# Second attention of a vision tower: part of the root moved to VectorE, a shorter gather lead, the class output turned by TensorE, and a weight sum moved to the expert stage

## The chip, the cores and the metric

The kernel runs on one core of a Trainium2 chip. The metric is the device time of one execution in microseconds. Engines are called TensorE (PE in the profile; PEld is its weight load), VectorE (DVE), ScalarE (ACT), GpSimd (POOL) and SyncE (SP). Loads and stores run on 16 DMA engines that SyncE, ScalarE and GpSimd feed.

## What is computed

64 images of 64 patches are turned into tokens of 128 numbers, two class tokens are put ahead of each image (66 tokens an image, 4224 in all, 33 tiles of 128), and four layers follow. The third is the one that is changed; the second gives its input and the fourth uses `wd_sum`:

```python
h = h + _L0_attn_ref(_layernorm(h), ...)        # first attention, 8 heads
h = h + _L0_ffn_ref(_layernorm(h), ...)         # 8 experts, 2 for each token
h = h + _L1_attn_ref(_layernorm(h), w_qkv)      # second attention, one head of 128
h = h + _L1_ffn_ref(_layernorm(h), ...)         # 64 splines, one for each token

def _L1_attn_ref(x, w_qkv):
    q, k, v = jnp.split(jnp.einsum('bnd,de->bne', x, w_qkv), 3, axis=-1)
    w = jax.nn.softmax(jnp.einsum('bqd,bkd->bqk', q, k) * 128 ** -0.5, axis=-1)
    return jnp.einsum('bqk,bkd->bqd', w, v)

# in _L1_ffn_ref: a token's spline is chosen by signs of its numbers and of
tile_sigs = jnp.sign(Wd.mean(axis=1))           # Wd: 64 x 128 x 128
```

## The kernel before

The residual stream `resid` stays on the chip as 33 tiles of 128 tokens; tile 32 (`PTILES`) holds the class tokens. The stages `patch_attention`, `experts`, `attention` and `splines` follow one another, each in a block of its own: a block begins when all engines have ended the one before.

**experts, main part.** 40 blocks of 256 slots. GpSimd gathers the tokens of a block by two indirect DMAs (`gather`, L1004) into a ring of four; TensorE transposes them (`turn`, L1087), computes two hidden layers of 256 (`hidden`, L1097 and L1099) and the output (`outputs`, L1109); ScalarE copies and applies the gate; VectorE copies the expert's weights (`copy_weights`, L1021, behind a register load), forms the activation (`activated`, L1029) and takes the output out of PSUM (`take_y`, L1038), which SyncE stores in `picked_y`. TensorE turns block b + 2 and computes the hidden layer of b + 1 before the output of b.

**attention.** 16 groups of 4 images, two tiles each. A unit is the tiles of one group; unit 0 is the class tile, unit u the tiles of group u - 1.
- GpSimd: `gather(u)` fetches the experts' output for the unit by four indirect DMAs (two for unit 0) into a ring of three, and `norm_scale(u)` computes 1/sqrt(variance + eps) of the unit's tiles in six dependent operations of two columns (`rsqrt_steps`, L83 to L89: add eps, power -0.5, and one Newton step in four). Order: gathers 0, 1, the constant, gather 2, then for each u root u and gather u + 3.
- VectorE: `add_picked(u)` adds the gathered rows with their weights (L1251) and makes the unit's mean and variance (L1256 to L1261); `normalise_group(g)` (L1264) waits for the root; `shift(g)` and `divide(g)` are the softmax around ScalarE's exponential. `group(g)` runs `normalise_group(g+2)`, `shift(g+1)`, `add_picked(g+4)`, `divide(g+1)`, the sum of the splines' down weights for 4 of 64 splines (L1299), then adds the attention's output to `resid` (L1302) and makes its statistics (L98). So the normalisation of group 2 stands at the head of group 0.
- TensorE: for each group projections, transposed probabilities, scores, `turn_x(g+2)` and the outputs. For each image there is one matmul for the 64 patch rows (L1421) and one for the two class rows (L1423), the latter with the two columns of probabilities as stationary and the 128 of the values as moving operand.
- ScalarE copies out of PSUM. The class output, 2 rows of 512 numbers a group, goes to `o_cls` (L1359).
- SyncE loads the projection weights (L1200) and 4 MB of down weights `wd` (L1201) at the head, and at the end moves the class output by two DMAs (L1204) into the rows of the class tile, `o_cls_rows`, which VectorE adds (L1322).

## Time and profile before

| | us |
|---|---|
| median of 3 timed runs (1188.67 to 1189.87) | 1189.22 |
| the profiled execution | 1192.03 |
| its span, from the first to the last instruction | 1189.9 |
| experts, main part: first gather to the last output | 447.6 to 571.0 |
| second attention: first instruction to the last statistics | 573.2 to 730.1 |

| busy, share of the span | PE | PEld | DVE | ACT | POOL |
|---|---|---|---|---|---|
| | 71% | 56% | 59% | 40% | 51% |

Times of rows are microseconds from the start of the span. A row of the order of time has its start, its duration, engine, line, operation, the tiles it writes and reads, their shapes, and how many instructions are merged in it; the brackets give the engine's idle time before it and what ended that. Shares over the whole span mix stages with different limits, so a stretch is read by itself. The granted clock of TensorE is given as a share of 2.4 GHz; its two levels are 1.00 and 0.50, and a mean between them is a mixture in time.

### The profile page before, as it was taken

The page shows a single profiled execution, that of the slowest core. Times are in us where ns is not written, and L with a number is a line of the kernel's source. Part 1 is how long each engine was busy: PE and PEld are TensorE (multiplying, and loading weights), DVE is VectorE, ACT ScalarE, POOL GpSimd, SP SyncE. Part 2 cuts the span into 40 slices and gives each one's busy share as a digit, 9 for nine tenths or more (in the row PEclk, how much of TensorE's full clock was granted, in tenths as well). Part 3 has the DMA queues.
Part 4 walks back from the last instruction along what each step waited for, and adds up shares of the span by engine and source line. Part 5 has one row for each costly group of instructions (what it writes and reads, how often), then busy time and mean ns, then how long its engine had stood idle before and what let it go on. Part 6 is the DMA issues. An engine that isn't in the chain of part 4 may idle for free. (4 is left out here: it accounts for less than half of the span.)

```text
span 1189.9 us, 26717 instructions
## 1 busy us (share of the span) xinstructions
PE 845.7 (71%) x8367; PEld 664.9 (56%) x8367; DVE 704.3 (59%) x1599; ACT 471.3 (40%) x1032; POOL 612.0 (51%) x925
## 2 busy tenths in 40 slices
PE   5999999999865637999178893424367767776750
PEld 5777777777744526999155551211255555555540
DVE  1575565656545484666257785777266666566652
ACT  0333333333332223444033332520165666666651
POOL 2677677777763057775577741600414443444321
PEclk9999899999965557999668886555555555555555
DMA  7432333323202302345511100100488888888865
GB/s 258 164 119 93 111 121 121 120 93 115 77 1 92 106 1 67 92 98 84 196 34 33 33 16 2 49 25 0 104 199 200 211 212 209 202 208 207 203 154 156
DMA packets 94032, 136.46 MB, mean 115 GB/s; under 512 B 12560, under 2 KB 80704, under 8 KB 85152
## 3 DMA queue, kind: packets, MB, share of 16 engines
q1 hardware_dynamic: 69840, 78.13, 21.2%
q10 hardware_dynamic: 15248, 39.52, 13.9%
q0 software_dynamic: 8896, 18.24, 6.5%
q8 instruction: 21, 0.34, 0.1%
q14 instruction: 27, 0.22, 0.1%
HBM read 117.56 MB, written 18.22 MB: 114 GB/s over the span
## 5 line engine op out<-in xcount | busy, mean ns | idle before, releaser
L500 PE MATMUL pa_tokens<-pa_w_patch,pa_x 128*128 128x128 f32 x1216 | 173.1, 287 | 13.1 <-DMA pa_x<-in_x_tail 13.1
L500 PEld LDWEIGHTS pa_tokens<-pa_w_patch,pa_x 128*128 128x128 f32 x1216 | 149.9, 195 | 27.0 <-issue 22.5
L2023 POOL DMA_INDIRECT y_rows<-bl_y,sp_to_row x66 | 66.5, 1007 | 174.3 <-ACTq L2146 160.2
L2119 ACT COPY bl_table<-tables 128x768 bf16 x132 | 99.9, 828 | 47.9 <-PE bl_ps_looked_up L2240 27.0
L282 POOL TENSOR_TENSOR tables<-pa_tables_parts,unit_mask 128x256 bf16 (+1 forms) x192 | 114.9, 628 | 4.4 <-POOL pa_tables_parts L277 4.4
L1004 POOL DMA_INDIRECT ex_xring<-xn_rows,ex_from_row x80 | 85.5, 1068 | 28.6 <-issue 23.8
L265 POOL TENSOR_TENSOR pa_probs<-pa_probs,pa_rsum 66x528 f32<-66x528 f32 x64 | 68.7, 1074 | 54.4 <-DVE pa_rsum L386 54.3
L2230 PE MATMUL bl_ps_y<-bl_wu,bl_hsT 128*64 128x128 f32 x264 | 37.0, 434 | 77.9 <-ACT bl_hsT L2133 77.9
L2069 DVE TENSOR_REDUCE bl_looked<-bl_ps_looked_up 128x128 f32<-128x384 f32 x132 | 72.8, 555 | 26.9 <-PE bl_ps_looked_up L2240 25.8
L1223 POOL DMA_INDIRECT at_got<-picked_y,dest_row x66 | 69.2, 1049 | 35.3 <-issue 18.3
L2063 DVE TENSOR_SCALAR bl_hot<-bl_cells,bl_grid 128x2048 bf16<-128x2048 bf16 x66 | 46.7, 750 | 59.5 <-DMA bl_cells<-cells 59.5
L2240 PEld LDWEIGHTS bl_ps_looked_up<-bl_table,bl_hot 128*64 128x64 bf16 x2112 | 61.3, 155 | 35.7 <-issue 21.4
L2007 POOL DMA_INDIRECT bl_x<-xn_rows,sp_from_row x66 | 64.4, 976 | 29.5 <-issue 19.1
L2240 PE MATMUL bl_ps_looked_up<-bl_table,bl_hot 128*64 128x48 bf16 x2112 | 69.2, 229 | 13.9 <-DVE bl_hot L2063 13.9
L456 ACT ACTIVATE pa_probs<-pa_probs 66x528 f32<-66x528 f32 x64 | 41.2, 643 | 89.0 <-DVE pa_probs L379 89.0
L2213 PE MATMUL bl_ps_h<-bl_xT,bl_wd 128*128 128x64 f32 x264 | 64.9, 428 | 9.5 <-DMA bl_wd<-in_spline_wd 8.9
L2213 PEld LDWEIGHTS bl_ps_h<-bl_xT,bl_wd 128*128 128x128 f32 x264 | 58.8, 328 | 20.3 <-issue 18.1
L2230 PEld LDWEIGHTS bl_ps_y<-bl_wu,bl_hsT 128*64 128x64 f32 x264 | 23.8, 218 | 82.0 <-ACT bl_hsT L2133 61.6
L460 ACT COPY pa_probsT<-pa_m 66x528 f32<-66x528 f32 x64 | 37.7, 590 | 71.5 <-PE pa_m L543 71.5
L378 DVE TENSOR_REDUCE pa_top<-pa_scores 66x8 f32<-66x528 f32 x64 | 44.8, 700 | 26.2 <-PE pa_scores L532 24.5
L2143 ACT ACTIVATE bl_y<-bl_ps_y,bl_wu 64x128 f32<-64x128 f32 x132 | 47.8, 362 | 30.7 <-PE bl_ps_y L2230 28.3
L543 PE MATMUL pa_m<-ident,pa_probs 66*66 66x66 f32 x512 | 44.1, 234 | 13.9 <-issue 12.5
(353 smaller groups left out, 1982.6 us busy)
## 6 DMA issues: line engine op xcount, KB each, us to landing
pa_x<-in_x SPq DMA_DIRECT2D x32, 1152.0 KB, 5.0
bl_cells<-cells ACTq DMA_DIRECT2D x33, 1024.0 KB, 7.7
bl_wu<-in_spline_wu SPq DMA_DIRECT2D x132, 65.0 KB
bl_wd<-in_spline_wd SPq DMA_DIRECT2D x132, 64.0 KB
picked_y<-ex_yring SPq DMA_DIRECT2D x40, 128.0 KB, 2.9
at_wd<-in_wd_sums SPq DMA_DIRECT2D x1, 4096.0 KB, 13.6
ex_w_all<-in_expert_w SPq DMA_DIRECT2D x1, 3600.0 KB, 13.2
xn_rows<-ex_xn SPq DMA_DIRECT2D x3, 704.0 KB, 7.0
```

The lines of the kernel that those rows point to most:

```text
L265: pool.tensor_tensor(probs[i][0:SEQ], probs[i][0:SEQ], rsum[0:SEQ, i, :, None].to_broadcast([SEQ, HEADS, SEQ]), ALU.mult).then_inc(s_p, 1)
L282: ch.mark(pool.tensor_tensor(tables[:, ds(g * EACH + k, 1), :, n, :, :].rearrange("p o q c u -> p (o q) c u"), parts[:, n, k * 2 * QS:(k + ...
L500: mm = nc.tensor.matmul(ps_tok[:, t * D:(t + 1) * D], x_patch[t][:, c, :], w_patch[:, c, :], start=(c == 0), stop=(c == PC - 1))
L1004: pool.indirect_dma_start(out=x[z][:, h, :], out_offset=None, in_=xn_rows, in_offset=bass.IndirectOffsetOnAxis(ap=from_row[:, c:c + 1], ax ...
L1223: pool.indirect_dma_start(out=got[z][:, k, n, :], out_offset=None, in_=picked_y, in_offset=bass.IndirectOffsetOnAxis(ap=dest_u[:, k, t:t + ...
L2007: pool.indirect_dma_start(out=x[z][:, pair, :], out_offset=None, in_=xn_rows, in_offset=bass.IndirectOffsetOnAxis(ap=from_row[:, c:c + 1], ...
L2023: pool.indirect_dma_start(out=y_rows, out_offset=bass.IndirectOffsetOnAxis(ap=to_row[:, c:c + 1], axis=0), in_=y[z][:, pair, :], in_offset ...
L2069: ch.mark(dve.tensor_reduce(looked[:, pair, :, :, half * HALF:(half + 1) * HALF].rearrange("p c u q -> p q (c u)"), ps_l[:, pair, half, 0: ...
L2119: nc.scalar.copy(table[b][z][:].rearrange("p q n c -> p (q n c)"), tables[:, ts[b]].rearrange("p q n c u -> p (q n c u)")).then_inc(s_tab, 1)
L2213: mm = nc.tensor.matmul(ps_h[:, now], wd[b][z][:], xT[z][:, now], start=True, stop=True)
L2230: mm = nc.tensor.matmul(ps_y[rows(b), b // 2 * D:(b // 2 + 1) * D], hsT[z][:, b // 2, rows(b)], wu[b][z][:, 0:P], start=True, stop=True)
L2240: mm = nc.tensor.matmul(ps_l[rows(b), b // 2, half, q * LOOK:(q + 1) * LOOK], hot[:, half * HALF + q, b * BLOCK:(b + 1) * BLOCK], table[b] ...
```

## The change

Five things, all in `experts` and `attention`:
- The root. GpSimd keeps only the power (`roots`); VectorE adds eps behind the statistics (`veps`, and it now waits for both means before) and does the four operations of the Newton step (`refine`) ahead of each normalisation.
- The gathers run two units ahead of the root and no longer three; the ring stays at three. The constant is set before the first gather.
- `add_picked(3)` moves from ahead of `shift(0)` to behind `divide(0)`.
- The class output: operands are swapped, so that PSUM holds it with the 128 numbers on the partitions and 8 columns a group. ScalarE collects 128 columns in `oT_cls`, and at the end TensorE transposes them into PSUM, from where VectorE adds. The two DMAs go.
- The down weights are loaded at the head of the experts' main part, and VectorE sums them there, 2 splines behind each of the last 32 blocks, in place of 4 splines in each group of the attention.

```diff
@@ experts
+            wd = sb("ex_wd", [P, SPLINES, P])
+            EACH = SPLINES // (EBLOCKS // 5 * 4)
@@ experts, sync
+                sp.dma_start(wd[:], a["wd_sums"]).then_inc(s_wd, 16)
                 for b in range(EBLOCKS):
@@ experts, vector
+                def sum_wd(b):
+                    n = b - EBLOCKS // 5
+                    if n >= 0:
+                        now = slice(n * EACH, (n + 1) * EACH)
+                        dve.wait_ge(s_wd, 16)
+                        dve.tensor_reduce(wd_sum[:, now], wd[:, now, :], AX_X, ALU.add).then_inc(s_sums, 1)
...
                     take_y(b)
+                    sum_wd(b)
+                dve.wait_ge(s_sums, SPLINES // EACH)
@@ attention, sync
             sp.dma_start(w_qkv[:], a["w_qkv"]).then_inc(s_w, 16)
-            sp.dma_start(wd[:], a["wd_sums"]).then_inc(s_wd, 16)
-            sp.wait_ge(s_c, GROUPS + 1)
-            for c in range(CLS):
-                sp.dma_start(o_cls_rows[c::CLS, :], o_cls[c:c + 1, :, :]).then_inc(s_rows, 16)
@@ attention, gpsimd
-            def norm_scale(u):
+            def roots(u):
                 pool.wait_ge(s_stats, u + 1)
-                rsqrt_steps(pool, ch, mv[:, :, 1], minus_half[:], veps[:], newton[:], rstd[:]).then_inc(s_rstd, 1)
-
+                pool.tensor_tensor(newton[:], veps[:], minus_half[:], ALU.pow).then_inc(s_root, 1)
+
+            pool.memset(minus_half[:], -0.5).then_inc(s_const, 1)
             gather(0)
             gather(1)
-            pool.memset(minus_half[:], -0.5).then_inc(s_const, 1)
             pool.wait_ge(s_const, 1)
-            gather(2)
             for u in range(GROUPS + 1):
-                norm_scale(u)
-                if u + 3 <= GROUPS:
-                    gather(u + 3)
+                roots(u)
+                if u + 2 <= GROUPS:
+                    gather(u + 2)
@@ attention, vector
-                for n in range(GT - 1):
+                for n in range(GT):
                     ch.mark(dve.bn_aggr(mv[:, n, :], unit_stats[:, n, :]))
                 ch.sync()
-                dve.bn_aggr(mv[:, GT - 1, :], unit_stats[:, GT - 1, :]).then_inc(s_stats, 1)
+                dve.tensor_scalar(veps[:], mv[:, :, 1], EPS, None, ALU.add).then_inc(s_stats, 1)
+
+            def refine(u):
+
+                dve.wait_ge(s_root, u + 1)
+                ch.step(dve.tensor_tensor(rstd[:], newton[:], newton[:], ALU.mult))
+                ch.step(dve.tensor_tensor(rstd[:], rstd[:], veps[:], ALU.mult))
+                ch.step(dve.tensor_scalar(rstd[:], rstd[:], -0.5, 1.5, ALU.mult, ALU.add))
+                ch.step(dve.tensor_tensor(rstd[:], rstd[:], newton[:], ALU.mult))
...
             def normalise_group(g):
-                dve.wait_ge(s_rstd, g + 2)
+                refine(g + 1)
...
-                now = slice(g * EACH, (g + 1) * EACH)
-                ch.mark(dve.tensor_reduce(wd_sum[:, now], wd[:, now, :], AX_X, ALU.add))
...
             normalise_group(1)
-            add_picked(3)
             shift(0)
             divide(0)
-            dve.wait_ge(s_wd, 16)
+            add_picked(3)
             for g in range(GROUPS):
                 group(g)
-            dve.wait_ge(s_rows, 16 * CLS)
-            ch.step(dve.tensor_tensor(resid[:, PTILES, :], resid[:, PTILES, :], o_cls_rows[:], ALU.add))
+            dve.wait_ge(s_rows, 1)
+            ch.step(dve.tensor_tensor(resid[:, PTILES, :], resid[:, PTILES, :], ps_c[:, 0:P], ALU.add))
@@ attention, scalar
-                nc.scalar.copy(o_cls[0:CLS, g * GROUP:(g + 1) * GROUP, :],
-                               ps_c[0:CLS, :].rearrange("p (i d) -> p i d", i=GROUP)).then_inc(s_c, 1)
+                nc.scalar.copy(oT_cls[:, g * GROUP:(g + 1) * GROUP, :],
+                               ps_c[:, 0:GROUP * CLS].rearrange("p (i c) -> p i c", i=GROUP)).then_inc(s_c, 1)
@@ attention, tensor
-                    mm = nc.tensor.matmul(ps_c[0:CLS, i * D:(i + 1) * D], probsT[0:SEQ, i, 0:CLS], values,
+                    mm = nc.tensor.matmul(ps_c[:, i * CLS:(i + 1) * CLS], values, probsT[0:SEQ, i, 0:CLS],
                                           start=True, stop=True)
...
+            pe.wait_ge(s_c, GROUPS + 1)
+            nc.tensor.transpose(ps_c[:, 0:P], oT_cls[:].rearrange("p i c -> p (i c)"), ident[:]).then_inc(s_rows, 1)
```

## Rows read from the trace of the kernel before

**Rows 1.** Stretches: length, busy us of the five engines, granted clock, DMA share, GB/s.
```profile
467.00:477.00 10.00, 10.00 (x66) 9.28 (x66) 6.55 (x15) 4.54 (x11) 7.63 (x8) 1.00 0.33 88
...
647.00:657.00 10.00, 10.00 (x65) 7.16 (x64) 6.71 (x22) 4.71 (x13) 7.94 (x15) 0.81 0.14 36
...
707.00:717.00 10.00, 9.70 (x74) 6.68 (x74) 7.01 (x23) 4.72 (x13) 1.70 (x6) 1.00 0.00 0
```

**Rows 2.** Waits of the second attention: who waited for whom, total, times, longest.
```profile
DVE at_xs L1264 <- POOL at_rstd L89: 27.1, 15, 5.0
...
POOL at_veps L83 <- DVE at_mv L1261: 9.1, 2, 5.2
...
DVE resid L1322 <- DMA at_o_cls_rows<-at_o_cls: 3.7, 1, 3.7
```

**Rows 3.** Order of time, GpSimd in one unit of the attention.
```profile
639.83 0.22 POOL L83 TENSOR_SCALAR at_veps<-at_mv 128x2 f32<-128x2 f32 x1
...
640.14 0.72 POOL L84 TENSOR_TENSOR at_rstd<-at_veps,at_minus_half 128x2 f32<-128x2 f32 x1
...
642.29 1.14 POOL L1223 DMA_INDIRECT at_got<-picked_y,dest_row  x1 [0.22 <-issue]
...
647.63 0.22 POOL L83 TENSOR_SCALAR at_veps<-at_mv 128x2 f32<-128x2 f32 x1
```

**Rows 4.** Order of time, VectorE and TensorE in groups 0, 12 and 13.
```profile
610.81 0.76 DVE L1264 TENSOR_SCALAR at_xs<-resid,at_mv,at_rstd 128x128 f32<-128x128 f32 x2 [2.21 <-POOL at_rstd L89]
...
704.11 0.72 DVE L1264 TENSOR_SCALAR at_xs<-resid,at_mv,at_rstd 128x128 f32<-128x128 f32 x2
...
708.66 0.67 DVE L1299 TENSOR_REDUCE wd_sum<-at_wd 128x4 f32<-128x512 f32 x1
...
710.21 0.72 DVE L1264 TENSOR_SCALAR at_xs<-resid,at_mv,at_rstd 128x128 f32<-128x128 f32 x2
...
711.06 0.44 PE L1379 MATMUL at_ps_x<-ident,at_xs 128*128 128x128 f32 x2 [0.30 <-DVE at_xs L1264]
```

**Rows 5.** Order of time, VectorE, two dependent small steps of the splines.
```profile
735.60 0.20 DVE L642 TENSOR_TENSOR sp_t<-sp_t,sp_veps 128x33 f32<-128x33 f32 x1
735.83 0.18 DVE L643 TENSOR_SCALAR sp_t<-sp_t 128x33 f32<-128x33 f32 x1
```

**Rows 6.** Order of time, TensorE: router (half clock), then class output of an image.
```profile
391.24 1.36 PEld L933 LDWEIGHTS ex_ps_logits<-ex_router,ex_xTs 128*128 128x128 f32 x6 [0.40 <-ACT ex_xTs L908]
...
700.51 0.38 PE L1423 MATMUL at_ps_cls<-at_v,at_probsT 66*2 66x128 f32 x2
...
700.82 0.43 PE L1421 MATMUL at_ps_o<-at_v,at_probsT 66*64 66x128 f32 x2
```

**Rows 7.** Start of the attention: the load (size, time to landing), then order of time.
```profile
at_wd<-in_wd_sums SPq DMA_DIRECT2D x1, 4096.0 KB, 13.6
...
573.64 0.42 SPq L1201 DMA_DIRECT2D at_wd<-in_wd_sums  x1
573.88 0.94 POOL L1223 DMA_INDIRECT at_got<-picked_y,dest_row  x1 [16.72 <-POOLq L955]
...
584.27 0.74 DVE L1251 SCALAR_TENSOR_TENSOR resid<-at_got,pick_w,resid 128x128 f32<-128x128 f32 x2 [13.30 <-DMA at_got<-picked_y,dest_row]
```

**Rows 8.** Order of time, start of the experts' main part, and two late blocks.
```profile
447.63 1.22 POOL L1004 DMA_INDIRECT ex_xring<-xn_rows,ex_from_row  x1 [4.54 <-POOLq L694]
...
451.67 0.94 POOL L1004 DMA_INDIRECT ex_xring<-xn_rows,ex_from_row  x1 [0.30 <-issue]
...
454.18 0.69 PE L1087 MATMUL ex_ps_xb<-ident,ex_xring 128*128 128x128 f32 x2 [1.88 <-DMA ex_xring<-xn_rows,ex_from_row]
...
561.24 0.42 DVE L1038 TENSOR_TENSOR ex_yring<-ex_ps_y,ex_wring 128x256 f32<-128x256 f32 x1 [0.24 <-PE ex_ps_y L1109]
...
564.08 0.42 DVE L1038 TENSOR_TENSOR ex_yring<-ex_ps_y,ex_wring 128x256 f32<-128x256 f32 x1 [0.24 <-PE ex_ps_y L1109]
...
564.90 0.63 DVE L1021 COPY ex_wring<-ex_w_all 128x900 f32 x1 [0.40 <-DVE ex_yring L1038]
```

More of the change, by code:

```diff
@@ L672, in norm_statistics, with experts @@
                                     op0=ALU.mult, op1=ALU.add)
-def experts(nc, resid, ident, a, s_turns, stats, routed, picks):
+def experts(nc, resid, ident, a, s_turns, stats, wd_sum, routed, picks):
     xn_rows, picked_y = routed
@@ L983, in experts @@
             s_ye = sem("ex_y_ready")
+            s_wd = sem("ex_wd_loaded")
+            s_sums = sem("ex_wd_sums_ready")
             s_sent = [sem(f"ex_y_stored{z}") for z in range(RINGS)]
@@ L1122, in _, with attention @@
                     outputs(b)
-def attention(nc, resid, ident, a, s_turns, stats, wd_sum, routed, picks):
+def attention(nc, resid, ident, a, s_turns, stats, routed, picks):
     with ExitStack() as ctx:
@@ L1160, in attention @@
         probsT = sb("at_probsT", [P, GROUP, SEQ])
[L1161 to L1162 removed]
+        oT_cls = sb("at_oT_cls", [P, IMAGES, CLS])
         s_w = sem("at_weights")
[L1165 removed]
         s_dve = sem("at_dve_chain")
[L1167 removed]
         s_got = [sem(f"at_got_loaded{z}") for z in range(RINGS)]
@@ L1170, in attention @@
         s_const = sem("at_constants")
-        s_rstd = sem("at_rstd_ready")
+        s_root = sem("at_roots_ready")
         s_xs = sem("at_xs_ready")
@@ L1188, in attention @@
         s_h = sem("at_o_taken")
-        s_c = sem("at_o_cls_taken")
-        s_rows = sem("at_o_cls_rows_moved")
+        s_c = sem("at_oT_cls_taken")
+        s_rows = sem("at_o_cls_in_psum")
         def images(ps, rows=P):
@@ L1308, in _ @@
             add_picked(0)
-            dve.wait_ge(s_rstd, 1)
+            refine(0)
             normalise(0, PTILES).then_inc(s_xs, 1)
@@ L2309, in build @@
                      *(mid.enter_context(nc.sbuf_tensor(f"pick_w{k}", [P, TILES], F32)) for k in range(PICKS)))
-            experts(nc, resid, ident, a, s_turns, stats, routed, picks)
-            attention(nc, resid, ident, a, s_turns, stats, wd_sum, routed, picks)
+            experts(nc, resid, ident, a, s_turns, stats, wd_sum, routed, picks)
+            attention(nc, resid, ident, a, s_turns, stats, routed, picks)
         splines(nc, resid, ident, a, scratch, out, tables, s_turns, stats, wd_sum)
```

7 lines of the change are left out of this document (removed).

## The prediction

> **What bounds the kernel now.** I read the view of cores first (one core, nothing to set apart), then the table of stretches, then the waits of the second attention, and last the order of time. The stages follow one another, each behind a barrier, so the edit is worth what the two stages that it touches give back.
>
> In the experts TensorE is busy for all 10 us of a stretch at the full granted clock [rows 1]: that stage is TensorE's, from the moment its first block is there. The second attention (573 to 730 us) is not. Its longest wait of the vector side is for `at_rstd`, 27.1 us in 15 times, and GpSimd in turn waits for VectorE only twice, both times after its last gather [rows 2]. So GpSimd sets the pace. One of its units lasts 7.80 us (639.83 to 647.63) [rows 3]: 2.46 us for the six operations of the root (639.83 to 642.29) and 5.34 us for four gathers. The groups of VectorE follow: its normalisation comes at 610.81 in group 0 and at 710.21 in group 13, 99.4 us for 13 groups, 7.65 us each. Only where the gathers have run out (704.11 to 710.21) does a group last 6.10 us, and then VectorE does not wait for the root [rows 4]. TensorE has the full clock (1.00, that is 2.4 GHz) in the stretch of 707 to 717 and a mean of 0.81 at 647 to 657, in the part that GpSimd paces [rows 1].
>
> **The change, part by part.**
>
> GpSimd, per unit. Of six operations the power alone stays: 0.72 us, and I allow 0.3 us for the waits ahead of it and behind it. 5.34 + 0.72 + 0.3 = 6.36 us instead of 7.80 [rows 3].
>
> VectorE, per group. Removed: the sum of the down weights, 0.67 us by its record at 708.66 [rows 4]; the next instruction starts a little before a record ends, so I count 0.6. Added: four small dependent operations (`refine`) and one more ahead of them (`veps`, behind a wait for the second mean). The trace has such a chain on 33 columns: from one start to the next 0.23 us [rows 5]. Five of them are 1.15 us; I take 1.05 for two columns (from 0.9 to 1.15). Group: 6.10 - 0.6 + 1.05 = 6.55 us. That is more than GpSimd's 6.36, so VectorE becomes the bound, at 6.6 us. `refine` waits for the root; queued behind it are the normalisation, and with it TensorE's `turn_x`. The root needs 0.9 us after the unit's statistics, while VectorE still has the division, the addition and two statistics to do (over 2 us), so the wait should be empty.
>
> One unit less ahead. Gather u+2 is issued behind root u and is wanted more than a group later; its four DMAs land some 3 us after the last issue where no large load runs (454.18 is 2.5 us after the issue at 451.67 [rows 8]). VectorE asks for it 1.4 us into the next group, some 2.5 us after it has landed by my times. Cost nil; if that margin went, each missing microsecond would stand in the group.
>
> Class output. The small matmul now has the 128 columns of the values as stationary and 2 moving. The pair takes 0.31 us now (700.51 to 700.82) [rows 6]. The nearest row with 128 stationary and few (8) moving columns is the router's: six pairs of load and matmul in 1.36 us at the half clock, 0.23 us each, so some 0.11 us at the full one, or 0.23 for two [rows 6]; with the gap of about 0.1 us at each change of shape 0.33. So from -0.1 to +0.1 us for each image, at most 0.4 us per group on TensorE, which has about 0.7 us to spare in a group of 6.6 us (5.8 us of work: 6.10 less the 0.30 it idles there [rows 4]). I take nil. The Trainium skill (TensorE: Matmul & The Clock Gate, LDWEIGHTS) gives a load as its columns over 1.2 GHz, whatever the clock, 107 ns; this row's 230 ns at the half clock is twice that, as fp32 goes in two loads. By that rule the pair would not shrink with the clock below 0.21 us, and the sum would stay as it is.
>
> Start of the attention. The 4 MB load goes away from here. Now the first gathers, issued from 573.88 on, are used only at 584.27 [rows 7]. Counted from the first GpSimd instruction, afterwards: six gathers at 0.94 + 0.30 us, as the row at 451.67 has them [rows 8], 1.25 each with rounding (7.6 with the constant), root 0 (8.4), then a unit every 4 x 1.25 + 1.0 = 6.0, so root 2 at 20.3; refine and normalise group 1 (21.7); transpose and scores at the half clock (23.7); shift, exponential, divide (26.3); `add_picked(3)`, now behind them, 2.4 (28.7); root 3 and refine (30.4), and the normalisation of group 0 starts. Now that is 610.81 - 573.88 = 36.9. Gain 6.5 us (4 to 8).
>
> Steady part: 13 x (7.65 - 6.6) = 13.6 us gained; from that 1.5 us for the first groups, in which TensorE still has the half clock.
>
> End. VectorE waits 3.7 us for two small DMAs of the class rows [rows 2]; a ScalarE copy of 8 columns and one transpose take their place, and run beside the addition and the statistics that VectorE has to do there anyway. Gain 3.7 (3 to 4). ScalarE's copy of each group, of 8 columns instead of 512, gets shorter; no row shows ScalarE as what the group waits for, so I take nil.
>
> Experts. The load of 4 MB takes 13.6 us [rows 7] and stood in the way of the gathers: the attention's first data came 10.6 us after its issue (573.64 to 584.27) [rows 7]. Now it is issued at the head of the experts' main part, at about 447.4: GpSimd's first gather stands at 447.63 [rows 8], and the load stood 0.24 us ahead of GpSimd's first in the attention. TensorE's second transposition stands at 454.18 and everything behind it is TensorE's own work [rows 8]. With the load ahead, the second block's rows come between 10.6 and 13.6 us after 447.4, 458.0 to 461.0: taken 459.4, a delay of 5.2 us (3.7 to 6.7). Nothing takes it back, as TensorE has no idle time later. The 32 sums of two rows, at most 0.4 us each by half of the 0.67 us row, lie between taking one output and copying the next weights. VectorE has 0.24 us idle before the one and 0.40 before the other, and the period is TensorE's, 564.08 - 561.24 = 2.84 us, read where VectorE takes each output [rows 8]. What is pushed (copy, first activation) is needed by TensorE about 1 us later. Cost nil; if the cover is gone, up to 0.67 each.
>
> **Sum**, against the profiled execution (1192.03 us, of which the span is 1189.9): +5.2 - 6.5 - 13.6 + 1.5 - 3.7 = -17.1, so 1174.9. The three timed runs have their median 2.8 us lower; set off from 1189.22 it is **1172.1 us**. A measurement of this kernel can tell about 0.2% (2.4 us) from no change.
>
> **The rivals.**
> - *The clock keeps falling (0.18).* For: the granted clock has a mean of 0.81 in the paced part [rows 1], and TensorE's 5.8 us of work at the full clock are 5.8 / 0.81 = 7.2 us at that mix. Against: in the last groups, with only 0.3 us idle each, it stays at 1.00. A group of 7.2 instead of 6.6: 13 x 0.6 = 7.8 us more, 1179.9.
> - *GpSimd stays the bound (0.08).* The gathers take 0.94 us when VectorE rests and 5.34 us for four with their gaps when it works [rows 3, 7]. If the denser VectorE stretches each by another 0.15 us, a unit lasts 6.95: 13 x 0.35 = 4.6 more, 1176.7. The Trainium skill (GPSIMD Engine Reference, Key points) says that GpSimd contends with VectorE instructions that have two SBUF inputs, and three of the four in `refine` are such; it gives no price.
> - *The load is hidden in the experts (0.08).* If the first rows slip past it, 5.2 us come back: 1166.9. Against: they did not in the attention [rows 7].
> - *Attention gives its start and its end only (0.06).* If root and refinement wait on one another so that a group still takes 7.65 us: 1172.1 + 12.1 (13.6 less the 1.5) = 1184.2. The change would then not do what it says.
> - *Slower: the sums bind the experts (0.05).* If a sum costs as much on two rows as on four (0.67 us) and all of it stands in VectorE's chain, 32 x 0.67 = 21.4 us come on top: 1193.5. It decides once VectorE's block, about 2.0 us of work and its 0.40 us of loading the register, passes TensorE's 2.84.
>
> **How the numbers follow.** The forecast has 0.55. Its own range is 1167 to 1177 (experts +-1.5, start -1.5 to +2.5, VectorE's five operations -2 to +1.3, TensorE up to +3). With the first two rivals and the early one within, 8 times in 10 give 1164 to 1181. Slower: 0.05. Within 0.2% (1186.8 to 1191.6): 0.03, from cases where two rivals meet. Faster: 0.92.
>
> **What would show it.** In the attention: groups 6.6 us apart at the normalisation; no GpSimd operation but gather and power; idle time of VectorE before `refine` near nil, of GpSimd before its power small but in nearly every unit; the first normalisation of group 0 about 30 us after GpSimd's first instruction; the last addition right behind the statistics. In the experts: the first hidden layer some 5 us later, the period still 2.84 us, each sum about 0.4 us. It would be wrong if the granted clock stays near 0.8 in the attention, if the period in the experts grows, or if VectorE waits for `at_got` in the steady part.

## The result and the profile after

The changed kernel takes 1185.48 us in the median (1181.57 to 1187.30), beside 1194.9 us (1188.67 to 1197.29) for the kernel before on the same chip: ratio 0.9925, interval 0.9907 to 0.9944. It is faster by some 9 us, or 0.75%. Forecast were 17, from 1189.22 to 1172.1; 1185.48 lies outside the range of 1164 to 1181. The forecast set off from the median of three executions of the kernel before; the twelve of the comparison have a median 5.7 us higher. The profiled execution took 1183.22 us (span 1181.3), 8.81 less than that of before.

The stretches again (length, busy us of TensorE, its loads, VectorE, ScalarE and GpSimd, granted clock, DMA share, GB/s), at the same times as in [rows 1]:

```profile
467.00:477.00 10.00, 10.00 (x66) 9.30 (x66) 6.67 (x14) 4.42 (x11) 7.11 (x8) 1.00 0.33 90
647.00:657.00 10.00, 10.00 (x60) 8.07 (x59) 8.39 (x34) 3.48 (x12) 4.75 (x6) 0.83 0.12 32
707.00:717.00 10.00, 9.28 (x54) 7.44 (x54) 3.75 (x12) 3.03 (x9) 0.00 (x0) 0.74 0.00 1
```

GpSimd has gone from 7.94 to 4.75 us of 10 in the paced part, VectorE from 6.71 to 8.39. In the last stretch the clock is 0.74 where before it was 1.00. The waits of the attention (who waited for whom: total, times, longest), against [rows 2]:

```profile
POOL at_newton L1233 <- DVE at_veps L1264: 25.6, 13, 5.6
...
DVE at_top L1291 <- PE at_ps_scores L1407: 17.6, 12, 3.2
...
DVE at_rstd L1269 <- POOL at_newton L1233: 7.7, 4, 2.5
DVE resid L1311 <- PE at_ps_cls L1431: 6.9, 4, 4.6
```

The same wait for the scores in the kernel before:

```profile
DVE at_top L1280 <- PE at_ps_scores L1399: 6.5, 5, 1.6
```

The two engines have changed places, as forecast: GpSimd now waits for VectorE in 13 units, VectorE for the root only 4 times. But VectorE waits 12 times and 17.6 us for TensorE's scores, where it waited 5 times and 6.5 us before, and that was not in the forecast. The order of time, GpSimd in one unit and the root's way to VectorE, against [rows 3, 4]:

```profile
637.70 0.94 POOL L1227 DMA_INDIRECT at_got<-picked_y,dest_row  x1 [0.30 <-issue]
...
640.63 0.72 POOL L1233 TENSOR_TENSOR at_newton<-at_veps,at_minus_half 128x2 f32<-128x2 f32 x1 [0.73 <-DVE at_veps L1264]
```
```profile
640.37 0.17 DVE L1264 TENSOR_SCALAR at_veps<-at_mv 128x2 f32<-128x2 f32 x1
...
642.42 0.14 DVE L1269 TENSOR_TENSOR at_rstd<-at_newton 128x2 f32<-128x2 f32 x1
642.60 0.16 DVE L1270 TENSOR_TENSOR at_rstd<-at_rstd,at_veps 128x2 f32<-128x2 f32 x1
642.79 0.17 DVE L1271 TENSOR_SCALAR at_rstd<-at_rstd 128x2 f32<-128x2 f32 x1
643.00 0.16 DVE L1272 TENSOR_TENSOR at_rstd<-at_rstd,at_newton 128x2 f32<-128x2 f32 x1
643.19 0.73 DVE L1275 TENSOR_SCALAR at_xs<-resid,at_mv,at_rstd 128x128 f32<-128x128 f32 x2
```

The refinement is 0.77 us (642.42 to 643.19). Now the groups, normalisation to normalisation. Three of them and all 13, in the columns of the stretches above:

```profile
636.80:643.19 6.39, 5.53 (x23) 3.96 (x24) 5.83 (x23) 1.81 (x6) 4.56 (x6) 0.76 0.15 41
643.19:652.02 8.83, 8.83 (x51) 7.50 (x50) 5.89 (x23) 2.96 (x9) 4.55 (x6) 0.69 0.12 30
622.44:629.62 7.18, 7.18 (x43) 5.73 (x42) 5.89 (x23) 2.67 (x8) 5.16 (x6) 0.74 0.15 38
605.80:701.36 95.56, 91.32 (x527) 72.35 (x528) 76.40 (x299) 33.05 (x102) 58.01 (x61) 0.77 0.13 33
```

Where TensorE has slack, a group is VectorE's: 6.39 us. Three of the 13 groups are of this kind (6.36 to 6.40 us). In six, the second and third rows among them, part of the work is at the half clock (1.2 GHz; means of 0.69 to 0.74), TensorE is busy from end to end, and the group is 7.18 to 8.83 us. Three more have a clock of 0.97 or 0.98 and still take 7.18 to 7.56 us with TensorE idle for only 0.25 us, more of its work falling in them (59 to 62 records against 23 or 24 in the groups of 6.4 us). The first, at 0.51, takes 7.93. The mean is 7.35 us, and the granted clock 0.77 over the 13, where before it was 0.83:

```profile
610.81:710.21 99.40, 89.50 (x540) 56.97 (x541) 75.47 (x248) 37.14 (x103) 70.26 (x122) 0.83 0.11 30
```

This row is the kernel before. Last the experts, against [rows 8]; the second transposition is the one at 457.13:

```profile
443.38 0.34 SPq L994 DMA_DIRECT2D ex_wd<-in_wd_sums  x1
444.16 1.21 POOL L1010 DMA_INDIRECT ex_xring<-xn_rows,ex_from_row  x1 [4.54 <-POOLq L694]
...
455.37 0.69 PE L1102 MATMUL ex_ps_xb<-ident,ex_xring 128*128 128x128 f32 x2 [13.97 <-DMA ex_xring<-xn_rows,ex_from_row]
...
457.13 0.69 PE L1102 MATMUL ex_ps_xb<-ident,ex_xring 128*128 128x128 f32 x2 [1.07 <-DMA ex_xring<-xn_rows,ex_from_row]
```

It stands 12.97 us behind the first gather; before it was 6.55 (454.18 - 447.63). The first part of the program, in which nothing was changed, ends at another time in each execution: the experts' first gather lay between 441.8 and 448.4 us in the traces of this study. So every stage is counted below from the end of the one before. Each number is the difference of two starts in one trace. "Experts" goes from the first gather to the last output taken by VectorE, "start" from there to the normalisation of group 0, "13 groups" to that of group 13, "last" to the last addition of the attention output, "class" to the statistics of the class tile.

| kernel | experts | start | 13 groups | last | class | clock in the 13 | ratio |
|---|---|---|---|---|---|---|---|
| before | 122.91 | 40.27 | 99.40 | 14.45 | 5.10 | .83 | 1 |
| changed | 129.34 | 32.30 | 95.56 | 18.92 | 1.27 | .77 | .9925 |
| before, class turned | 123.10 | 40.27 | 97.95 | 19.19 | 1.27 | .77 | .9995 |
| before, root only | 122.29 | 37.56 | 102.73 | 16.76 | 5.16 | .80 | .9992 |
| before, sums only | 129.49 | 40.23 | 101.31 | 16.08 | 5.10 | .83 | 1.0029 |
| changed, class in rows | 129.35 | 32.38 | 92.07 | 17.35 | 5.09 | .85 | .9937 |
| the same, 66 weight columns | 128.65 | 32.05 | 91.82 | 14.98 | 5.10 | .88 | .9934 |
| changed, class with 66 moving | 128.78 | 32.16 | 97.65 | 16.74 | 1.28 | .78 | .9953 |
| changed, load split | 124.91 | 32.06 | 96.95 | 15.36 | 1.27 | .75 | .9904 |
| changed, no refinement | 129.70 | 30.40 | 90.22 | 16.65 | 1.28 | .81 | .9867 |
| changed, refinement earlier | 128.76 | 32.05 | 96.85 | 17.17 | 1.27 | .76 | .9912 |
| rows and split load | 124.34 | 32.30 | 91.78 | 17.49 | 5.12 | .85 | .9845 |
| mixed class, split, earlier | 124.96 | 32.32 | 91.38 | 13.96 | 1.61 | .88 | .9815 |
| the same, TensorE kept busy | 124.51 | 32.55 | 92.99 | 14.42 | 1.60 | .86 | .9810 |

Changed against before, of the profiled pair: experts +6.43, start -7.97, groups -3.84, last +4.47, class -3.83, together -4.74; the unchanged parts ahead (-3.47) and behind (some -0.4) make the rest of the 8.6 us between the spans. So the stages of this pair show 4.7 us of gain, and the medians 9.4. One execution of each kernel was traced, and stages with the same instructions differ between traces (the last part takes 15.36 us with the split load and 18.92 in the changed kernel), so what the difference between 4.7 and 9.4 consists of is not settled.

### The profile page after: what moved, and what is told of

Same layout as the page of the kernel before. It is cut to its first block and busy times, and to the rows that moved or that the text cites. A ratio compares the mean times of both kernels' runs of the same rounds, so it can differ in the third digit from the quotient of the medians.

```text
span 1181.3 us, 26701 instructions
## 1 busy us (share of the span) xinstructions
PE 849.7 (72%) x8368; PEld 683.6 (58%) x8368; DVE 715.3 (61%) x1700; ACT 466.6 (39%) x1032; POOL 590.5 (50%) x840
## 5 line engine op out<-in xcount | busy, mean ns | idle before, releaser
L1010 POOL DMA_INDIRECT ex_xring<-xn_rows,ex_from_row x80 | 81.4, 1018 | 37.5 <-PE ex_ps_xb L1102 19.5
L1227 POOL DMA_INDIRECT at_got<-picked_y,dest_row x66 | 66.7, 1011 | 18.6 <-issue 18.6
L1035 DVE SCALAR_TENSOR_TENSOR ex_act<-ex_ps_h,ex_wring,ex_gate 128x256 f32<-128x256 f32 x80 | 38.5, 481 | 26.8 <-ACT ex_gate L1082 26.2
```

Of the source, the lines that this page charges most:

```text
L1010: pool.indirect_dma_start(out=x[z][:, h, :], out_offset=None, in_=xn_rows, in_offset=bass.IndirectOffsetOnAxis(ap=from_row[:, c:c + 1], ax ...
L1227: pool.indirect_dma_start(out=got[z][:, k, n, :], out_offset=None, in_=picked_y, in_offset=bass.IndirectOffsetOnAxis(ap=dest_u[:, k, t:t + ...
```

## The experiments

The "turned" class output is the changed form, with the 128 columns of the values as weights and 2 moving columns; "in rows" is the form of before, with 2 weight columns and 128 moving. Theory A at the outset: the changed kernel misses its 6.6 us groups because TensorE's granted clock falls, and it falls more often than before because of the turned class output. Rivals: the clock falls in any form (B); or VectorE's longer chain is what holds (F). Apart from these, the experts' load is a cost of its own. Each letter below is defined in the expectation that names it.

The experiments ran on two chips, on which the kernel before takes 1191.15 to 1191.9 us, while the times expected for the variants of the changed kernel, up to the earlier refinement, mostly start from 1185.5 us, taken beside 1194.9. A median in microseconds therefore flatters them by some 3 us. The ratio to the kernel before on the same chip does not; taken times 1194.9 it gives 1187.4 us for rows, 1187.0 for padded rows, 1189.3 for 66 moving columns, 1179.0 without refinement, 1184.4 for the earlier one and 1183.4 for the split load, each to some 2 to 4 us.

### The class output

**a_class_rows**: in the changed kernel, the class output as it was.

```diff
-mm = nc.tensor.matmul(ps_c[:, i * CLS:(i + 1) * CLS], values, probsT[0:SEQ, i, 0:CLS],
+mm = nc.tensor.matmul(ps_c[0:CLS, i * D:(i + 1) * D], probsT[0:SEQ, i, 0:CLS], values,
```

> The changed kernel with one part undone: the class output is again 2 partitions x 128 columns an image (128 moving columns), copied by ScalarE and moved to rows by two DMAs at the end. All else as changed (1185.5 us, group 7.35 us, mean granted clock .78 from 617 to 717 us). Theory A (the turned class matmul, which moves 2 columns instead of 128 while TensorE's record stays busy, makes the granted clock fall more often): the clock of the steady part rises to .85 or more, the group falls to 6.6 to 6.9 us, that is 13 x 0.45 to 0.75 = 6 to 10 us less, less up to 3 us for the two DMAs at the end: 1176 to 1182 us. Theory B (the clock falls whatever the form of the class matmul): group 7.2 to 7.5 us, end 0 to 3 us later: 1185 to 1189 us.

**a_class_wide**: the turned form, with 66 moving columns.

```diff
-mm = nc.tensor.matmul(ps_c[:, i * CLS:(i + 1) * CLS], values, probsT[0:SEQ, i, 0:CLS],
+mm = nc.tensor.matmul(ps_c[:, i * SEQ:(i + 1) * SEQ], values, probsT[0:SEQ, i, :],
```

> The changed kernel, but each class matmul moves all 66 columns of the image's probabilities (the same weights, the values) instead of the 2 class columns; of its output ScalarE copies the 2 class columns as before, so the result is the same and 64 columns are computed for nothing. Theory A (few moving columns let the clock fall): more work at a higher clock, granted clock .85 or more, group 6.6 to 7.0 us, 1175 to 1181 us in all. Theory B (the form does not matter): clock about .78 as in the changed kernel, the group 7.35 us plus 0 to 0.4 us for the added columns, 1185 to 1191 us.

**a_rows_pad**: the form in rows, with 66 weight columns.

```diff
-mm = nc.tensor.matmul(ps_c[0:CLS, i * D:(i + 1) * D], probsT[0:SEQ, i, 0:CLS], values,
+mm = nc.tensor.matmul(ps_c[0:SEQ, i * D:(i + 1) * D], probsT[0:SEQ, i, :], values,
```

> The changed kernel with the class output in rows as before (values as 128 moving columns, two DMAs at the end), but with all 66 columns of the probabilities as weights instead of the 2 class columns; 64 rows are computed for nothing. So far the granted clock over the whole span was .712 to .718 with 2 moving columns, .717 to .719 with 66 and .721 to .725 with 128. Theory A1 (it goes with the moving columns): .721 to .725 again, steady part .83 to .87, 1182 to 1186 us. Theory A2 (it goes with the time that TensorE loads wide weights, 66 x 128 in the turned form and 66 x 2 in rows): .714 to .719, steady part .75 to .80, mean group 7.3 to 7.6 us, 1186 to 1191 us.

**b_class_turned**: the kernel before with the turned form alone.

> The kernel before with only the class output turned (2 moving columns, then one transposition at the end in place of two DMAs). Theory A (this form lowers TensorE's granted clock): clock of the steady part .83 falls to .75 to .79, mean group 7.65 grows to 7.8 to 8.1 us, 3 to 3.7 us come off the end: 1189 to 1193 us on a chip where the kernel before takes 1191. Rival (GpSimd's unit of 7.65 us covers the slower TensorE): the clock may fall, but the group stays 7.65 us, and only the end's gain is seen: 1187 to 1188 us.

Measured: rows 1183.34 us (ratio 0.9937, 0.9915 to 0.9959), padded rows 1183.44 (0.9934, 0.9913 to 0.9954), 66 moving columns 1186.03 (0.9953, 0.9937 to 0.9970), before with the turned form 1192.72 (0.9995, 0.9971 to 1.0018). The 13 groups, in the columns used above, of rows, padded rows and 66 moving columns in this order:

```profile
603.52:695.59 92.07, 84.84 (x527) 54.22 (x528) 76.24 (x299) 36.61 (x102) 55.09 (x61) 0.85 0.13 35
```
```profile
606.68:698.50 91.82, 84.61 (x544) 59.41 (x545) 76.30 (x300) 36.17 (x104) 55.06 (x61) 0.88 0.13 35
```
```profile
605.56:703.21 97.65, 92.95 (x527) 71.63 (x528) 76.85 (x300) 32.80 (x102) 55.00 (x61) 0.78 0.13 33
```

VectorE's busy time is the same in all (76.2 to 76.9 us); what differs is the clock, and with it TensorE's time. Rows have 8 groups of 6.36 to 6.42 us where the changed kernel has 3, but their mean is 7.08 us (92.07 / 13), above the 6.6 to 6.9 that theory A gave them. That the matmul itself is no dearer is seen at equal clock, first two rows turned (changed kernel), then two in rows (the kernel with rows):

```profile
690.44 0.38 PE L1431 MATMUL at_ps_cls<-at_probsT,at_v 66*128 66x2 f32 x2
690.75 0.43 PE L1429 MATMUL at_ps_o<-at_v,at_probsT 66*64 66x128 f32 x2
```
```profile
706.30 0.38 PE L1435 MATMUL at_ps_cls<-at_v,at_probsT 66*2 66x128 f32 x2
706.61 0.43 PE L1433 MATMUL at_ps_o<-at_v,at_probsT 66*64 66x128 f32 x2
```

0.31 us from one to the next in both; at the half clock 0.52 (718.51 to 719.03 turned) and 0.51 (711.19 to 711.70 in rows). The clock over the whole span, of every timed execution, does not overlap between the forms: 0.712 to 0.718 in the changed kernel, 0.719 to 0.726 in the two with rows; 0.711 to 0.716 for before with the turned form, 0.717 to 0.724 for before itself. So the turned form lowers the clock in both surroundings: the half of theory A that concerns the form is borne out, its size is not. What about the form does it is open. The padded rows came about as A1 had them, which puts it down to the moving columns (0.88 in the 13 groups), and against A2, the time of the weight loads: 66 weight columns in place of 2 do not lower the clock. But A had said that 66 moving columns in the turned form would bring 0.85 or more and 1175 to 1181 us, and that kernel did what B said: 0.78 in the groups, hardly more than the changed kernel's 0.77, a group of 7.51 us, 1186.03 in all. Only over the span are its means between the two (.715, .718 and .724 for 2, 66 and 128 moving columns). The step to 128 also exchanges the operands, goes from 128 weight columns to 66 or 2, and brings back ScalarE's longer copy, so that the moving columns alone decide is argued, not shown.

In the total the form hardly counts: the intervals of the changed kernel (0.9907 to 0.9944) and of the one with rows (0.9915 to 0.9959) overlap. From group 0 to the last addition (two columns of the table added) the four kernels with VectorE's 6.40 us group and the turned form take 112.3 to 114.5 us, the two with rows 109.4 and 106.8; the turned form then saves 3.8 us of DMA wait. Expected for rows were 1176 to 1182 us; 1183.34 lies above, and by the ratio (1187.4) the total is B's. In the kernel before, the turned form did not stretch the groups that GpSimd paces (7.5 to 8.15 us, mean 7.53 with the last two), against theory A's 7.8 to 8.1, although the clock fell to 0.77 as A said: there the rival was right about the groups. In that one trace the loss is in the last part, 19.19 against 14.45 us, and it eats the 3.83.

### The root and the sums, each alone

**b_root_only**: the kernel before with the root part.

> The kernel before with only the root part of the change (GpSimd's single power step, VectorE's refinement, gathers one unit less ahead): the class output as before, the down weights loaded and summed in the attention as before. Theory I (the parts add, and the full-clock group is VectorE's work, now 6.40 plus 0.6 us for the sum of weights = 7.0 us): experts as in the kernel before, first group 7 to 8 us earlier, mean group 7.3 to 7.5 us, 1178 to 1183 us, so that moving the weight sums earns nothing net in the changed kernel. Rival J (most of the gain came with the sums' leaving VectorE): mean group 7.6 us or more, 1184 us or more.

**b_sums_only**: the kernel before with the sums moved.

> The kernel before with only the splines' down weights loaded and summed in the experts, as in the changed kernel; root, gathers and class output as before. Theory K (neither the root nor the sums gains alone: with the old root GpSimd's unit of 7.65 us stays the bound, and only both edits together bring VectorE's group to 6.40 us): experts 6.4 us longer (122.9 to 129.3), attention's start 5 us shorter (40.3 to 35), 13 groups as before (99 to 100 us), ratio to before .998 to 1.003. Rival L (the sums' leaving VectorE is the gain of the steady part): 13 groups in 94 us or less, ratio .993 to .997.

Measured: root only 1191.49 us (0.9992, 0.9969 to 1.0015), sums only 1196.36 (1.0029, 1.0007 to 1.0050). I had given the root alone 8 to 13 us (theory I); it brought none, and rival J, a mean group of 7.6 us or more and 1184 us or more, is what came. The sums alone are slower than the kernel before, by 0.07 to 0.50%. That is within theory K's 0.998 to 1.003, but the rest is not: of its 5 us at the attention's start none came, and the 13 groups took 101.31 us, not 99 to 100. The groups of the root alone (VectorE is the fourth number after the stretch):

```profile
635.59:642.77 7.18, 6.32 (x29) 4.07 (x30) 6.62 (x25) 2.60 (x7) 5.15 (x5) 0.77 0.14 38
642.77:650.49 7.72, 6.72 (x57) 4.65 (x55) 6.72 (x25) 3.23 (x9) 4.57 (x5) 0.99 0.13 34
650.49:657.67 7.18, 6.32 (x25) 3.33 (x26) 6.62 (x25) 2.45 (x7) 5.17 (x5) 0.68 0.14 37
657.67:666.86 9.19, 8.20 (x61) 6.09 (x59) 6.70 (x24) 3.38 (x10) 4.58 (x5) 0.87 0.10 29
```

With the sum of weights still there VectorE's group is 7.18 us, and every second one is 7.65 to 9.51: a mean of 7.90, more than the 7.65 that GpSimd set. The sums alone leave GpSimd's pace, 7.8 us and a wait for the root:

```profile
DVE at_xs L1275 <- POOL at_rstd L89: 19.4, 11, 2.2
```

Only with both does the group come down, to 6.40 where TensorE lets it. The start is of the same kind. With the sums alone the first rows are there early, but the root is behind three units of gathers on GpSimd:

```profile
578.88 0.94 POOL L1234 DMA_INDIRECT at_got<-picked_y,dest_row  x1 [18.35 <-POOLq L955]
```
```profile
582.66 0.74 DVE L1262 SCALAR_TENSOR_TENSOR resid<-at_got,pick_w,resid 128x128 f32<-128x128 f32 x2 [6.37 <-DMA at_got<-picked_y,dest_row]
593.52 0.35 DVE L1275 TENSOR_SCALAR at_xs<-resid,at_mv,at_rstd 128x128 f32<-128x128 f32 x1 [9.17 <-POOL at_rstd L89]
```

14.64 us from the first gather to the first normalisation, as in the kernel before (14.62), though the load is gone. With the root alone it is the load that holds:

```profile
578.31 0.74 DVE L1247 SCALAR_TENSOR_TENSOR resid<-at_got,pick_w,resid 128x128 f32<-128x128 f32 x2 [13.47 <-DMA at_got<-picked_y,dest_row]
```

Two limits of nearly equal length stand side by side; either edit alone shortens the start by 0.04 or 2.71 us, both by 7.97.

### The refinement

**a_no_refine** (the four operations left out) and **a_hoist** (the same four, earlier).

> The changed kernel without the four VectorE operations that refine GpSimd's root (the root is used as it comes; the refinement is left out), 0.78 us less on VectorE in each group. Theory E (TensorE at its mixed clock is the bound of the steady part; VectorE waits for its scores 12 times): the group falls by no more than 0.15 us, 1183 to 1185.5 us, half of what is gained at the attention's start. Theory F (VectorE's chain from statistics to normalised tiles is what TensorE waits for, and its idle time is what lets the clock fall): the group falls by 0.5 to 0.8 us, 1175 to 1179 us.

> The changed kernel with the four refining steps of the next unit's root moved ahead of the wait for the attention output (groups 0 to 12), where VectorE was idle for 1.43 us in front of the sum at 611.98 us; nothing else. Theory G (in the groups in which TensorE is late, the chain from its output through VectorE's sum, statistics, refinement and normalisation back to TensorE's next transposition is part of the loop, and 0.78 us of it goes): mean group 6.8 to 7.05 us instead of 7.35, 1178 to 1182 us. Rival H (at the full clock VectorE is full with 6.40 us of work, whatever its order, and in the other groups TensorE's own work sets the time): group 7.2 to 7.5 us, 1184 to 1187 us.

```diff
+                if g + 3 < GROUPS:
+                    refine(g + 4)
                 dve.wait_ge(s_o, g + 1)
```

Measured: without refinement 1175.37 us (0.9867, 0.9846 to 0.9889), refinement earlier 1182.24 (0.9912, 0.9878 to 0.9946). Two groups of the first:

```profile
648.83:654.40 5.57, 5.25 (x33) 3.77 (x32) 5.15 (x21) 2.19 (x7) 4.45 (x6) 0.88 0.18 47
633.99:641.64 7.65, 7.65 (x45) 6.20 (x44) 5.43 (x20) 2.72 (x9) 5.62 (x6) 0.72 0.14 35
```

VectorE's group falls from 6.40 to 5.57, TensorE's (7.18, 7.65) remain, and the mean is 6.94, 0.41 less. So neither E (at most 0.15) nor F (0.5 to 0.8) has the group, though the total, 1179.0 by the ratio, is at the upper end of F's 1175 to 1179 us. Beside the kernel before on the chip of each, some 7 us are gained over the changed kernel (0.9925 - 0.9867). In the traces the 13 groups give 5.3, the start 1.9 and the last part 2.3, the latter no more than it varies between traces. The refinement's 0.77 us are on the path in the groups that are VectorE's. Moved ahead of a wait they change nothing that can be told: 96.85 us for the 13 groups, and the interval holds the changed kernel's ratio. The trace is H's, but it is of the slowest of the six executions (1187.04 us); the median, 1182.24, lies between G's 1182 and H's 1184, and by the ratio it is H's 1184.4.

### The load, and the kernels put together

**a_load_split**: the 4 MB in 8 parts, each behind an output store.

```diff
-                sp.dma_start(wd[:], a["wd_sums"]).then_inc(s_wd, 16)
...
+                    if b < 8:
+                        now = slice(b * 8, (b + 1) * 8)
+                        sp.dma_start(wd[:, now, :], a["wd_sums"][:, now, :]).then_inc(s_wd, 16)
```

> The changed kernel, but the 4 MB of the splines' down weights are loaded in 8 parts of 512 KB, each issued behind one of the first 8 output stores of the experts, instead of whole ahead of the first gathers. Theory C (the load in front of the first gathers holds TensorE's start back by some 6 us: its first transposition came 6.4 us later against the first gather than in the kernel before): that delay goes and the block period stays 2.84 us, 1179 to 1181 us. Rival D (the bytes cost the same wherever they run, as they now compete with the gathers of the steady blocks): blocks 1 to 8 grow by 0.5 to 0.8 us each, 1184 to 1187 us.

Measured 1179.0 us (0.9904, 0.9878 to 0.9929). First and second transposition, 4.11 and 6.62 us behind the first gather:

```profile
445.54 1.21 POOL L1012 DMA_INDIRECT ex_xring<-xn_rows,ex_from_row  x1 [4.54 <-POOLq L694]
...
449.65 0.69 PE L1104 MATMUL ex_ps_xb<-ident,ex_xring 128*128 128x128 f32 x2 [6.87 <-DMA ex_xring<-xn_rows,ex_from_row]
...
452.16 0.69 PE L1104 MATMUL ex_ps_xb<-ident,ex_xring 128*128 128x128 f32 x2 [1.82 <-DMA ex_xring<-xn_rows,ex_from_row]
```

The experts take 124.91 us: 4.4 of the 6.4 us come back, 2.0 stay. They do not lie in the blocks beside which the parts are loaded: there VectorE takes its outputs 2.84 us apart (2.79 to 2.89) as before. They are one wait, in front of the first sum:

```profile
482.48 0.42 DVE L1046 TENSOR_TENSOR ex_yring<-ex_ps_y,ex_wring 128x256 f32<-128x256 f32 x1 [0.24 <-PE ex_ps_y L1126]
485.29 0.42 DVE L1054 TENSOR_REDUCE wd_sum<-ex_wd 128x2 f32<-128x256 f32 x1 [2.39 <-DMA ex_wd<-in_wd_sums]
```

This output and the next are 4.97 us apart (482.48 to 487.45). The kernel lets the first sum wait for all eight parts (`dve.wait_ge(s_wd, 16 * 8)`), the last of them issued at 480.49, although the sum reads only rows of the first. A wait by part, or sums that begin one block later, should win most of the 2.0 us back; no run has tried it, and the three kernels below carry the same wait. D's growth of every block did not come. The median is at the lower end of C's 1179 to 1181; by the ratio the total is 1183.4, above C's range and just under D's, and the one wait is 2.0 us of that.

**best1**: rows and split load together.

> The changed kernel with two parts altered: the class output in rows as before, and the 4 MB of down weights loaded in 8 parts behind the first 8 output stores of the experts. Theory (the two act in different stages and add): experts 124.9 us instead of 129.3 (as in the split load), 13 groups in 91.5 to 93 us at a granted clock of .85 to .88 instead of 95.6 to 97.7 at .75 to .78, the last three groups in 15 to 17.4, the class output 5.1 instead of 1.3: 1176 to 1179 us, ratio .986 to .989. Rival (the clock's pattern is an accident of when the stage starts, and changes with the split load): 13 groups in 95 us or more, ratio .991 or more.

**best3**: only the last group turned; 60 images go by DMA while it runs.

```diff
+            sp.wait_ge(s_c, GROUPS)
+            for c in range(CLS):
+                sp.dma_start(o_cls_rows[c:EARLY * CLS:CLS, :], o_cls[c:c + 1, 0:EARLY, :]).then_inc(s_moved, 16)
...
+            dve.wait_ge(s_moved, 16 * CLS)
+            ch.step(dve.tensor_tensor(resid[:, PTILES, :], resid[:, PTILES, :], o_cls_rows[:], ALU.add))
             dve.wait_ge(s_rows, 1)
             ch.step(dve.tensor_tensor(resid[:, PTILES, :], resid[:, PTILES, :], ps_c[:, 0:P], ALU.add))
```

> As the kernel with rows and split load, and beyond it: only the last group's class output is turned and transposed, the 60 other images' rows go by two DMAs while that group runs, so that no DMA is waited for at the end; and the refinement stands ahead of the wait for the attention output. Theory: steady part as with rows (91.5 to 93 us), class output 1.3 to 2 us instead of 5.1, nothing from the refinement's place: 1172.5 to 1176 us, ratio .983 to .986. Rival (the two DMAs, or the fuller PSUM reads, delay the last groups by as much as they save): 1176 us or more.

**best3_warm**: with 60 needless transpositions on TensorE at the attention's start.

> The same as the mixed class output with split load and moved refinement, with 40 needless transpositions of the identity on TensorE while it waits for the first unit of the attention (12.7 us without work in the changed kernel), and 20 more before the second (5.6 us). Theory M (the half clock of the first two counted groups, .51 and .70 to .86 granted, 7.9 and 8.7 us, comes from that idle time): they take 6.4 to 7.6 us each, and the kernel is 2 to 4 us shorter than the one without. Rival N (VectorE's and the gathers' chain sets those groups, or the clock falls again in the 3.75 us of idle time just before them): within 1 us of the one without; if the transpositions are in the way, up to 2 us longer.

Measured: best1 1175.05 us (0.9845, 0.9816 to 0.9874), best3 1170.79 (0.9815, 0.9785 to 0.9844), best3_warm 1172.55 (0.9810, 0.9778 to 0.9842). The stages add as expected, and the medians of best1 and best3 are 1 to 2 us below what I had given them. (The trace of best1 is of its slowest execution, 1181.33 us.) The end of best3 waits for no DMA:

```profile
709.50 0.42 DVE L1327 TENSOR_TENSOR resid<-resid,at_ps_o 128x256 f32<-128x256 f32 x1 [3.47 <-PE at_ps_cls L1458]
...
710.47 0.29 DVE L1346 TENSOR_TENSOR resid<-resid,at_o_cls_rows 128x128 f32<-128x128 f32 x1
710.79 0.29 DVE L1348 TENSOR_TENSOR resid<-resid,at_ps_cls 128x128 f32<-128x128 f32 x1
```

best3 beats both given kernels, the changed one by about 1.1% as the two ratios stand. Keeping TensorE busy raised the clock from 0.50 to 1.00 and 0.78 in the two stretches of idle time before the first group (first row with, second without, 580 to 586 us), but the first two groups stay 7.21 and 9.14 us (7.21 and 8.69 without), the first of them at a clock of 0.50 in both:

```profile
580.00:586.00 6.00, 3.29 (x31) 3.08 (x30) 3.04 (x14) 0.27 (x1) 4.91 (x8) 1.00 0.17 44
```
```profile
580.00:586.00 6.00, 0.45 (x1) 0.18 (x1) 3.04 (x15) 0.27 (x1) 4.96 (x7) 0.50 0.16 44
```

M, which had put the half clock of the first groups down to that idle time, is out. N had named another place, and the traces have it: from 598 to 601 us the clock is 1.00 in both kernels, and then TensorE idles for 3.75 us just before group 0. Without the transpositions:

```profile
605.07 0.68 PE L1410 MATMUL at_ps_x<-ident,at_xs 128*128 128x128 f32 x2 [3.75 <-DVE at_xs L1288]
```

With the transpositions it is the same 3.75 us, ahead of 604.45. No run filled this last gap, so that it is what halves the clock of group 0 is likely, not shown. The medians are 1.8 us apart, a little more than N's 1 us; the ratios agree.

## Why the prediction was half right

**Direction, and the move of the bound,** held. GpSimd left the bound, VectorE took it, and where TensorE lets it the group is 6.40 us; forecast were 6.55, taken as 6.6. The five added operations came out at 0.94 us (0.77 and 0.17 for `veps`) against 1.05.

**The steady part** is the step that failed: 13 x (7.65 - 6.6) = 13.6, less 1.5, became 3.84, with a group of 7.35 us. The step took TensorE to have 0.7 us to spare in a group of 6.6, which holds only at the full clock; the clock was 0.77 over the 13 groups, the sign of being wrong that the prediction itself had named, and VectorE waited 17.6 us for TensorE's scores. (The 0.30 us of idle time behind its 5.8 us of work stand in front of group 13; in the group from 704.11 to 710.21 TensorE was busy for 5.38 us. At the full clock the groups in rows have 5.8 all the same.) The rival "the clock keeps falling" had this mechanism and its size, a group of 7.2 us and 1179.9 us in all, with a chance of 0.18. I gave it so little because the last groups of the kernel before ran at 1.00. They ran so in one traced execution, for 10 us, with the class output in rows. Its price was also read at 0.81, the clock of before, as if the edit left the clock alone.

**Class output, "nil".** I weighed the time of the two matmuls and was right in that (0.31 us in either form). What the edit does to the granted clock (.85 and .88 in rows, .75 to .78 turned) was not in the sum. By the rows of the table it costs 3 to 8 us between group 0 and the last addition. It does not explain the whole miss: the 13 groups were to take 87.3 us (13 x 6.6 + 1.5) and took 95.56, but with the class output in rows they still take 92.07 and 91.82. Of the 8.3 us that are missing 3.5 to 3.7 go with the form, and 4.5 to 4.8 are missing in either form; the clock of the rows kernels (0.85 and 0.88) is not the full one either. Why the clock falls there stays open.

**End, -3.7.** The DMA wait went as costed: 5.10 to 1.27 us. In the same trace the last part grew from 14.45 to 18.92. The turned form put alone into the kernel before has 19.19. But this part varies from trace to trace: 14.45 to 17.49 us in the kernels with rows, 15.36 to 19.19 in those with the turned form, and 15.36 in the one with the split load, whose attention has the same instructions as the changed kernel's. So the 4.47 us were not in the sum, and how much of them is the form's is not settled.

**Start, -6.5.** Measured -7.97, within the 4 to 8. The count of GpSimd's issues was a way to see it; that either edit alone would give next to nothing was not seen.

**Experts, +5.2.** Measured +6.43, within 3.7 to 6.7. I took the middle of the load's landing; the second transposition came at 13.8 us after the issue (443.38 to 457.13), behind the 13.6 us that the load had taken in the attention [rows 7]. The sums are hidden as costed: each follows the taking of an output, 0.41 us, and the next copy comes 2.85 us after the last (499.73 to 502.58), the period of before:

```profile
501.75 0.42 DVE L1044 TENSOR_TENSOR ex_yring<-ex_ps_y,ex_wring 128x256 f32<-128x256 f32 x1 [0.24 <-PE ex_ps_y L1124]
502.09 0.41 DVE L1052 TENSOR_REDUCE wd_sum<-ex_wd 128x2 f32<-128x256 f32 x1
502.58 0.63 DVE L1027 COPY ex_wring<-ex_w_all 128x900 f32 x1
```

**GpSimd** waits for VectorE 13 times, so the rival "GpSimd stays the bound" did not come. The 66 gathers of the attention have a median of 0.99 us before and 0.95 in the changed kernel, so VectorE's denser work did not stretch them; no run here separates the contention that the Trainium skill names (GPSIMD Engine Reference, Key points).

**The load of weights.** The Trainium skill (TensorE: Matmul & The Clock Gate, LDWEIGHTS) gives one load time, columns over 1.2 GHz, without a clock. These rows do not agree: the records of the two loads of a turned class output are 0.30 us at 1.00 and 0.50 at 0.50. The prediction explained its 230 ns by two loads for each fp32 matmul. There are two, but each has a record of its own: the six records at 391.24 belong to three matmuls, so 230 ns is one load and its gap.

```profile
690.44 0.30 PEld L1431 LDWEIGHTS at_ps_cls<-at_probsT,at_v 66*128 66x128 f32 x2 [0.17 <-issue]
```
```profile
718.51 0.50 PEld L1431 LDWEIGHTS at_ps_cls<-at_probsT,at_v 66*128 66x128 f32 x2 [0.33 <-issue]
```

**Range.** Two things put 1185.48 outside. The starting point: from 1194.9, the median of twelve executions, the same sum gives 1177.8 and the range 1169.7 to 1186.7, which holds the measured time. And the gain: 17.1 forecast, 9.4 measured. In the traced pair the terms are 8.3 (steady part), 4.5 (last part) and 1.2 us (experts) worse than forecast, and 1.5 (start) and 0.1 (class output's wait) better, 12.4 in all; the unchanged parts, which vary from trace to trace, were 3.9 us shorter in that pair and hide a third of it. The range ended at 1181 because the rivals stood one at a time.

## What to carry to other kernels

When an edit takes the bound away from one engine, price the next group by every engine at the clock that the trace shows in that very stage, and not at its best stretch. An edit that saves a wait may also change what TensorE is granted, as the turned operands did here: compare the granted clock of every execution beside the time. Two edits that each gain nothing can gain together when two limits stand side by side, so undo each alone before dropping one; and a large load ahead of small gathers can be cut up and put behind them, with each use waiting for its own part alone. A stage's time from one trace is no more certain than its spread between traces of the same code: look at that before giving a few microseconds a cause. And set a forecast off from as many executions as the comparison will have.

## What was not expected of the hardware

- With TensorE busy for the whole of a group (8.83 of 8.83 us) the granted clock was 0.69, and in four groups of 6.40 us in a row with 5.6 to 5.8 us busy (rows form) it was 1.00. A busy TensorE did not keep the clock.
- The same image's class output, 0.31 us in two forms, went with a clock over the whole span of 0.712 to 0.718 with 2 moving columns and 0.721 to 0.725 with 128.
- 4 MB loaded in one piece ahead of the gathers held TensorE up by 6.4 us; in 8 pieces of 512 KB, behind output stores, the blocks beside them kept their 2.84 us, and the 2.0 us that stay are one wait for the last piece.
